# Joining a graph layer's attention and finish, giving padding rows of its own, and turning the finish's matmuls round

**Profile.** The page is one execution under the profiler, slowest core; times in us unless marked ns, Lnnn a source line. Parts: engine busy times, 40 slices in busy tenths (PEclk is TensorE's granted clock), DMA queues, the critical chain, the costliest instruction groups (busy, mean ns, idle before and its releaser), DMA issues. The chain is left out here.

```text
span 2483.4 us, 42084 instructions
## 1 busy us (share of the span) xinstructions
PE 1902.5 (77%) x12180; PEld 1397.5 (56%) x12180; DVE 1485.9 (60%) x3973; ACT 430.6 (17%) x839; POOL 1270.6 (51%) x1290
## 2 busy tenths in 40 slices
PE   6555499987766687777777777687787775999998
PEld 3242377652235586666666655585576654566665
DVE  8878477458877985686539743884358553222222
ACT  0130133047745000100010001000010001222211
POOL 2777677730027677477737773777546771000000
PEclk9999899988877898888778987797678877999999
DMA  3000000310001122121221212122214211000000
GB/s 122 1 1 2 11 10 10 115 40 0 1 18 41 48 53 51 41 53 53 53 37 52 53 53 38 52 53 54 41 42 153 53 53 19 3 0 0 0 0 10
DMA packets 56393, 92.52 MB, mean 37 GB/s; under 512 B 25917, under 2 KB 40361, under 8 KB 55498
## 3 DMA queue, kind: packets, MB, share of 16 engines
q0 software_dynamic: 40768, 63.28, 11.1%
q1 hardware_dynamic: 15498, 27.55, 3.2%
HBM read 75.38 MB, written 15.29 MB: 37 GB/s over the span
## 5 line engine op out<-in xcount | busy, mean ns | idle before, releaser
L1571 POOL DMA_INDIRECT arena<-node_rows,idx x894 | 855.0, 956 | 421.8 <-issue 199.3
L1419 PE MATMUL ps<-arena,scratch 128*128 128x145 f32 x3720 | 667.2, 335 | 183.4 <-DVE scratch L1523 91.9
L1419 PEld LDWEIGHTS ps<-arena,scratch 128*128 128x128 f32 x3720 | 574.7, 218 | 277.6 <-issue 271.6
L1523 DVE TENSOR_SCALAR scratch<-lane,rec,logits 128x128 f32<-128x128 f32 x1860 | 525.6, 362 | 278.8 <-PE ps L1419 273.4
L2023 PE MATMUL ps<-arena,h_sb 128*128 128x512 f32 (+1 forms) x720 | 255.8, 513 | 0.1
L689 POOL DMA_INDIRECT sorted_edges<-rec,idx x177 | 183.9, 1039 | 81.3 <-issue 52.7
L503 POOL DMA_INDIRECT paired_edges<-attr_part,idx x167 | 175.9, 1053 | 87.7 <-issue 50.0
L2023 PEld LDWEIGHTS ps<-arena,h_sb 128*128 128x128 f32 x720 | 135.9, 190 | 115.3 <-issue 114.8
L1376 PE MATMUL ps<-scratch,arena 128*128 128x80 bf16 x2880 | 155.1, 212 | 46.5 <-DVE scratch L1460 27.9
L1376 PEld LDWEIGHTS ps<-scratch,arena 128*128 x2880 | 139.0, 104 | 62.4 <-issue 56.2
L2109 DVE TENSOR_TENSOR arena<-ps,arena 128x512 f32<-128x512 f32 (+1 forms) x36 | 21.3, 592 | 227.0 <-PE ps L2023 227.0
(11 more groups left out here) (393 smaller groups left out, 2309.2 us busy)
## 6 DMA issues: line engine op xcount, KB each, us to landing
arena<-node_rows,idx POOLq DMA_INDIRECT x930
edge_counts<-arena SPq DMA_DIRECT2D x1, 6400.0 KB, 19.5
arena<-edge_counts SPq DMA_DIRECT2D x1, 6400.0 KB, 19.5
sorted_edges<-rec,idx POOLq DMA_INDIRECT x177
paired_edges<-attr_part,idx POOLq DMA_INDIRECT x167
node_rows<-h_sb SPq DMA_DIRECT2D x12, 192.0 KB, 2.0
sorted_edges<-rec SPq DMA_DIRECT2D x1, 2112.0 KB, 11.5
rec<-sorted_edges SPq DMA_DIRECT2D x1, 2112.0 KB, 8.0
```

Of the source, the lines that this page charges most:

```text
L1419: mm = pe.matmul(g.ps[:, bass.ds(at + hd * g.HEAD, STEP)], hot[:, c % HOTS, hd, :], ring[:, c % SLOTS, :], start=False, stop=True, skip_gr ...
L1523: last = dve.tensor_scalar(hot[:, k, hd, :], g.lane[:], g.rec[:, ch, R_DLO:R_DLO + 1], lg[:, ch, hd:hd + 1], ALU.is_equal, ALU.mult)
L1571: pool.indirect_dma_start(ring[:, ch % SLOTS, 0:D], None, g.table, bass.IndirectOffsetOnAxis(ap=g.idx[:, 0, ch:ch + 1], axis=0)).then_inc( ...
```

**Starting point.**

| what | before |
|---|---|
| median time of three runs | 2486.66 us |
| the profiled execution's own time; its span | 2485.17 us; 2483.4 us |
| granted TensorE clock, mean | 0.879 |
| TensorE, VectorE, GpSimd busy | 77%, 60%, 51% |
| gathers of the layers, L1571 | 894, mean 956 ns, with 0.30 us between two |
| GpSimd's wait ahead of the first gathers, L969 | 188.6 us |
| sums of a layer, L1419, last matmuls (second layer) | 1257.30 to 1260.06 us; the last chunk's weights loaded at 1258.73 |
| sums of a chunk some way before | gather issued at 1242.43, weights loaded at 1245.22 |
| finish matmuls L1907 and L1908, second layer | 60 pieces of 128 columns from 1271.24, ten transposes from 1281.78 |
| finish, first instruction, L1868 | 996.4 us in the first layer, 2072.9 in the fifth |
| `node_rows` store, issue to landing | 2.0 us |
| fourth network, L2023 | 40 pieces of at most 512 columns in 17.17 us |

**Task.**

```python
xw = x @ W
xj = xw[src] + edge_emb;  xi = xw[dst]
alpha = leaky_relu(sum(xi * att_i) + sum(xj * att_j))
ea = exp(alpha - segment_max(alpha, dst)[dst])
alpha = ea / (segment_sum(ea, dst)[dst] + EPS)
aggr = segment_sum(xw[src] * alpha, dst)
h = relu(aggr.mean(heads) + b)          # no relu after the fifth
```

**Patch.**

1. Both scatters get 128 spare rows, and each spare place goes to its own.
2. A record that no edge fills gets the source p + 1 (p its partition, from 0) in place of 0; such records have weight zero.
3. `attention` no longer opens a block: a layer's attention and finish are emitted into one block, and VectorE waits for the last sum on a semaphore.
4. The finish multiplies with the layer's weights as the stationary operand and up to 384 columns of transposed means as the moving one. The result is the transposed `hT`; the node rows `h` come from it by a transpose and a copy, where before `h` came first and `hT` was made from it. The matmuls of one group of tiles are placed between the transposes of the next ones, and each waits for the side copies that it reads, not for all.

```diff
-    sorted_d = nc.dram_tensor("sorted_edges", [P * NCH + 1, REC], F32).ap()
-    pairs_d = nc.dram_tensor("paired_edges", [P * NC2 + 1, PAIR], F32).ap()
+    sorted_d = nc.dram_tensor("sorted_edges", [P * NCH + P, REC], F32).ap()
+    pairs_d = nc.dram_tensor("paired_edges", [P * NC2 + P, PAIR], F32).ap()
...
             for n, rows in enumerate((g.NC2, g.NCH)):
-                dve.tensor_scalar(g.spill[:, n:n + 1], g.part[:], float(g.ODD), float(P * rows), ALU.is_gt, ALU.mult)
+                dve.tensor_scalar(g.small[:, 0, n:n + 1], g.part[:], float(P * rows - 1), None, ALU.add).then_inc(beyond, 1)
+            dve.wait_ge(beyond, 2)
+            for n in range(2):
+                dve.scalar_tensor_tensor(g.spill[:, n:n + 1], g.part[:], float(g.ODD), g.small[:, 0, n:n + 1], ALU.is_gt, ALU.mult)
...
-        dve.tensor_copy(g.idx[:, 0, :], rec[:, :, R_SRC]).then_inc(g.sources, 1)
+        empty = near[:, 0, :]
+        c.step(dve.tensor_scalar(empty, rec[:, :, R_REAL], 0.0, g.part[:, 0:1], ALU.is_equal, ALU.mult))
+        dve.tensor_tensor(g.idx[:, 0, :], empty, rec[:, :, R_SRC], ALU.add).then_inc(g.sources, 1)
...
-        with nc.Block(name=f"b2_finish_{l}") as block:
+        with nc.Block(name=f"b2_{l}") as block:
+            summed = attention(g, block, f"b2_{l}", H, F, w_l, None, g.attr_part[:, :, l * H:(l + 1) * H], 0 if l else g.ahead, l == L - 1)
...
+                dve.wait_ge(summed, g.CH)
                 dve.memset(side[:, :, AT - 1:AT], 1.0)
...
                 for n, p, e in trios:
                     dve.wait_ge(q["out"], n + 1)
-                    dve.tensor_scalar(g.h[:, p:e, :], bank[n][:, 0:(e - p) * D].rearrange("p (k d) -> p k d", d=D),
-                                      g.floor2[:, l:l + 1], None, ALU.max).then_inc(q["h"], 1)
+                    dve.tensor_scalar(g.hT[:, p * P:e * P], bank[n][:, 0:(e - p) * P], g.floor2[:, l:l + 1], None,
+                                      ALU.max).then_inc(q["hT"], 1)
...
-                for n, p, e in trios:
+                def multiply(n):
...
                     pe.wait_ge(q["rows_copied"], n + 1)
-                    pe.wait_ge(q["side_copied"], 2 * len(trios))
-                    for t in range(p, e):
-                        at = bank[n][:, (t - p) * D:(t - p + 1) * D]
-                        for hd in range(H):
-                            pe.matmul(at, meanT[:, 2 * n + hd, t - p, :], w_l[:, hd * F:(hd + 1) * F], start=hd == 0, stop=False)
-                        mm = pe.matmul(at, sideT[:, t, :], g.ew[:, l, :], start=False, stop=True)
-                    mm.then_inc(q["out"], 1)
+                    pe.wait_ge(q["side_copied"], side_ready[n])
+                    into = bank[n][:, 0:(e - p) * P]
+                    for hd in range(H):
+                        pe.matmul(into, w_l[:, hd * F:(hd + 1) * F], meanT[:, 2 * n + hd, 0:e - p, :].rearrange("p k e -> p (k e)"),
+                                  start=hd == 0, stop=False)
+                    pe.matmul(into, g.ew[:, l, :], sideT[:, p:e, :].rearrange("p k e -> p (k e)"),
+                              start=False, stop=True).then_inc(q["out"], 1)
...
+                pe.wait_ge(q["sides"], 1)
+                turn_means(0)
+                turn_means(1)
+                multiply(0)
+                turn_means(2)
+                multiply(1)
+                turn_means(3)
+                turn_back(0)
+                multiply(2)
+                turn_back(1)
+                multiply(3)
+                turn_back(2)
+                turn_back(3)
...
+                def copy_rows(n):
+                    p, e = trios[n][1:]
                     act.wait_ge(q["h_turned"], n + 1)
-                    act.copy(g.hT[:, p * P:e * P], bank[n + 4][:, 0:(e - p) * P])
+                    act.copy(g.h[:, p:e, :].rearrange("p k d -> p (k d)"), bank[n + 4][:, 0:(e - p) * D]).then_inc(q["h"], 1)
```

More of the change, by code:

```diff
@@ new lines, in _ @@
+    @block.tensor
+    def _(pe):
+        pe.wait_ge(q["folded"], 1)
+        for b in range(NB):
+            for on in (0, HALF):
+                mm = pe.matmul(bank[6][on:on + HALF, b * S:(b + 1) * S], g.hT[:, b * HALF:(b + 1) * HALF],
+                               folded, start=True, stop=True)
+        mm.then_inc(q["scores"], 1)
+        if not raw:
+            for t in range(T):
+                if t >= 4:
+                    pe.wait_ge(q["rows_copied"], t - 3)
+                pe.matmul(rows[t % 4][:, 0:HF], g.hT[:, t * P:(t + 1) * P], weights_[:, 0:HF],
+                          start=True, stop=True).then_inc(q["rows"], 1)
+        pe.sem_inc(q["masked"], 2)
+        pe.sem_inc(q["reduced"], 2)
+        pe.wait_ge(q["split"], 1)
+        with pe.Fori(0, GROUPS // 2) as i:
+            for u in range(2):
+                pe.wait_ge(q["masked"], 2 * i + u + 1)
+                for k in range(CB):
+                    c = (2 * i + u) * CB + k
+                    for part in range(3):
+                        mm = pe.matmul(bank[4 + u][:, k * H * 2 * NB:(k + 1) * H * 2 * NB], g.onehotT[:, bass.ds(c * P, P)],
+                                       scores[:, part].rearrange("p h s b -> p (h s b)"), start=part == 0, stop=part == 2)
+                mm.then_inc(q["looked"], 1)
+        pe.wait_ge(q["logits"], 1)
+        for b in range(HG):
+            tr = pe.transpose(bank[b // 4][0:GC, (b % 4) * P:(b % 4) * P + P], lg[:, (b % G) * GC:(b % G + 1) * GC, b // G], g.ident[:])
+        tr.then_inc(q["edge_rows"], 1)
+        for way, (scan, row_, carry, back) in enumerate(((q["scan0"], q["row0"], q["carry0"], q["carry0_turned"]),
+                                                         (q["scan1"], q["row1"], q["carry1"], q["carry1_turned"]))):
+            pe.wait_ge(scan, 1)
+            for n in range(G):
+                tr = pe.transpose(bank[2 + way][0:H, n * GC:(n + 1) * GC], ends[0:GC, way, n, :], g.ident[0:GC, 0:GC])
+            tr.then_inc(row_, 1)
+            pe.wait_ge(carry, 1)
+            for n in range(G):
+                tr = pe.transpose(bank[6 + way][0:GC, n * H:(n + 1) * H], rowbuf[0:H, 2 * way + 1, n * GC:(n + 1) * GC],
+                                  g.ident[0:H, 0:H])
+            tr.then_inc(back, 1)
+        pe.wait_ge(q["maxima"], 1)
+        for b in range(HG):
+            tr = pe.transpose(bank[4 + b // 4][:, (b % 4) * GC:(b % 4 + 1) * GC], M0[:, b * P:(b + 1) * P], g.ident[0:GC, 0:GC])
+        tr.then_inc(q["max_turned"], 1)
+        pe.wait_ge(q["shifted"], 1)
+        for b in range(8):
+            pe.matmul(bank[b], g.zerob[:, 0:P], g.zerob[:], start=True, stop=True, skip_group_check=True)
+        last_at = (T - 1) // PER_BANK * 512 + (T - 1) % PER_BANK * STEP
+        for r in range(0, CH, 2 * RING):
+            n = min(2 * RING, CH - r)
+            _, packed = nc.values_load_multi_w_load_instructions(
+                g.offsets[0:1, r // 2:(r + n) // 2], engines=[mybir.EngineType.PE], min_val=0,
+                max_val=(g.HEAD + 1) * last_at, skip_runtime_bounds_check_because="a sum of at most T - 1 tile widths")
+            for c in range(r, r + n):
+                pair = packed[(c - r) // 2]
+                at = nc.s_assert_within((pair >> 11) & (g.HEAD - 1) if c % 2 else pair & (g.HEAD - 1), 0, last_at,
+                                        skip_runtime_bounds_check_because="a sum of at most T - 1 tile widths")
+                pe.wait_ge(q["hots"], c + 1)
+                if raw:
+                    landed(pe, c)
+                    pe.wait_ge(q["act_side"], c // RING + 1)
+                    for hd in range(H):
+                        mm = pe.matmul(g.ps[:, bass.ds(at + hd * g.HEAD, STEP)], hot[:, c % HOTS, hd, :], ring[:, c % SLOTS, :],
+                                       start=False, stop=True, skip_group_check=True)
+                else:
+                    pe.wait_ge(q["act_side"], c + 1)
+                    mm = pe.matmul(g.ps[:, bass.ds(at, HF + H)], hot[:, c % HOTS, 0, :], msg[:, c % HOTS, :],
+                                   start=False, stop=True, skip_group_check=True)
+                mm.then_inc(q["summed"], 1)
@@ new lines, in _, with sweep @@
+    @block.vector
+    def _(dve):
+        c = Chain(dve, q["dve"])
+        dve.tensor_copy(folded, weights_[:, HF:HF + S]).then_inc(q["folded"], 1)
+        c.step(dve.memset(scores, 0.0))
+        dve.wait_ge(q["scores"], 1)
+        found = bank[6][:, 0:NB * S].rearrange("p (b s) -> p b s", b=NB)
+        if bias is not None:
+            last = dve.tensor_tensor(left[:, 0], found, bias[:, HF:HF + S].unsqueeze(1).broadcast_to([P, NB, S]), ALU.add)
+        else:
+            last = dve.tensor_copy(left[:, 0], found)
+        c.step(last)
+        ends_of = ((slice(0, HALF), 0, slice(0, H)), (slice(HALF, P), 1, slice(H, S)))
+        for n in range(3):
+            for on, side, cols in ends_of:
+                last = dve.tensor_copy(scores[on, n, :, side, :].rearrange("p h b -> p b h"), left[on, n, :, cols])
+            if n < 2:
```

(157 more changed lines are left out.)

231 lines of the change are left out of this document (29 added, 202 removed).

**Outcome.** Faster: a run takes 2.4% less time than it did.

The median fell from 2487.82 us (four runs of the kernel before) to 2426.64 us (2424.10 to 2427.81, four runs). The ratio is 0.9761, with a 95% interval of 0.9740 to 0.9782. The forecast was 2428 us, in a range of 2410 to 2448.

The account below looks back on a forecast made before the run. GpSimd's gather issue nearly fills a layer's 269 us, so shortening the gap between layers counts fully, as does the pair scatter's landing. Sum 15 + 5 x (3 + 6) = 60 us less, giving 2428 us, range 2410 to 2448.

Parts of the forecast that it names:

- the pairs' scatter: Before the layers: with a row for each place the last pair scatter lands some 3 us after issue, saving about 15 us.
- the end of the sums: End of each layer's gathers, where all-padding chunks read row 0: spread rows should give about 3 us a layer.
- the meeting between two blocks: Between a layer's sums and finish: without the block's end VectorE starts 2 us sooner in each layer.
- the finish: End of each layer: standing weights and overlap, against node rows that come last, net 4 us a layer.
- The scatter of the other list: Before the layers: the same repair shortens only GpSimd's chain, which idles for 188.6 us later, so it gives nothing.
- the turned matmuls: In the finish: 24 pieces of up to 384 columns for 60 of 128, about 6.5 us for 10.6, overlapping transposes and copies.
- The late store: In the finish: node rows come last, behind a transpose and a copy, and the store (2.0 us) waits for them.
- The way to a slower time: Late store at low TensorE clock outweighs barrier and weights by 5 us a layer, scatter not row bound: about 2500 us; slower 0.01.

Follow-up runs that it names:

- the first comparison: The whole change against the kernel before, four runs of each: median 2426.64 us against 2487.82, ratio 0.9761 (0.9740 to 0.9782).

**Why the prediction was right, and where it was not.**

The prediction said 2428 us and the kernel took 2426.6. It summed 15 us from the pairs' scatter and, for each of five layers, 3 us at the end of the sums, 2 us of the meeting between two blocks, and 4 us of the finish: 60 us. Measured were 61 in the first comparison, and 53 by the medians when both kernels were run again (2478.2 and 2425.5 us). The 25 us at the end of the sums came as sized, the scatter was somewhat larger than said, and the finish was worth less than half of what was said. That the sum came within 2 us is luck: in the traces a low clock in one finish of the kernel before, worth 8 us, fills most of the gap.

**The main cause** is that many transfers of one DMA instruction no longer go to one row of device memory, at two places where the kernel waits for them. With the joined block, this makes 43 of the 58 us that the traces show: 18.4 us in the pairs' scatter and 24.4 us at the end of the layers' sums.

**The scatter (15 us said, 18 in the traces).** 126 of the 128 places of the last pair scatter shared one row, and the list could be read back 18.7 us after its issue. With a row for each it was 3.0 us, in the kernel that had only this changed. VectorE's first pair sum came 18.0 us earlier there, and that kernel took 0.9939 of the time of before (0.9909 to 0.9969), which is 8 to 23 us. The prediction counted only the landing; with the spare rows VectorE also started 3.8 us after the list's load was issued and not 5.3. The 15.7 us of landing over 126 writes are 0.12 us each, an estimate. The Trainium skill, in "DMA: Bandwidth & Descriptors", section "Rules for kernel authors", says that for a row repeated within one scatter each duplicate's write goes out on its own and one lands. No run here shows the single writes; the queue's packets are as many with a row for each (40768). The Trainium skill, "DMA: Bandwidth & Descriptors", section "Specifications", says that transfers under 512 B are done as read-modify-write. These writes are 12 B each, but they are so with a row for each too, and land in 3.0 us; and the gathers below are slowed with rows of 512 B that are only read. So that alone is not the reason. The scatter of the other list, sorted by destination, was held in the same way, and its repair was said to be worth nothing. The load of that list moved from 540.0 to 518.4 us, but the first gathers wait for the node rows, stored at 705.0: the step held.

**The end of the sums, with the meeting of the engines (25 us said, 24.4 measured).** The last chunks of a layer are all empty, and their gathers all read row 0: 224 packets of 0.46 MB held the DMA engines for 52.7% of 16 us. With a row for each partition it was 10.1%, for the same bytes. TensorE's last sum then ended 4 us after the last gather's issue and not 7.4. What the prediction did not see is that its two terms hang together. With the sources spread alone the kernel took 0.9983 of the time of before, about 4 us of the 15 forecast for it, because the finish, in its own block, still began 7.86 us after the last gather's issue in four of five layers. With the block joined alone it was 0.9968, about 8 us. With both it was 0.9880, by the medians 25.6 us. The meeting of the engines was over at a fixed time after the last gather in these four layers, and hid what was gained ahead of it. What sets that time was not found. The profile names TensorE's sequencer as the last to come, but TensorE's last sum had ended 4 us earlier; that the time follows GpSimd's last gather points to GpSimd, which no run shows.

**The finish (20 us said, 8 measured): the step that failed.** The prediction said that the turned matmuls take 6.5 us for 10.6, at 0.43 us for 512 columns, and that they overlap the transposes and copies; net 4 us a layer. The new finish alone took 0.9968 of the time of before (0.9956 to 0.9981), and its stretch was 0.9 to 1.9 us shorter per layer at like clock. Two sizes were off. In the trace after, four pieces of 384 columns took 1.46 us (1242.36 to 1243.82), 0.365 us each and not three quarters of 0.43, which is 0.32. Each of three groups of six such pieces took 2.30 us and the single tile 0.96: 7.9 us in all. Turning the matmul saved 2.7 us of 10.5, not 4.1. The Trainium skill, "TensorE: Matmul & The Clock Gate", section "Back-to-back issue gap", says that the spacing of matmuls is set by weight load and matmul both, and in its figures few columns cost more than their share; the rows agree, with 0.18 us a piece for 128 columns (60 pieces in 10.5 us) and 0.38 for 384 (six in 2.30). And the overlap is poor: TensorE alternates between transposes and multiplies and waits 0.4 to 0.9 us for ScalarE's copies ahead of three of the four groups of multiplies. With the new finish alone the second layer's multiplies began 3.4 us sooner, and the next gather only 1.7 us sooner. The late store, which the prediction named against the change, costs little: the next gather starts 3.2 us after VectorE's last instruction of the finish, 2.9 before.

**What hid the error.** The traces show 15.5 us in the finishes of four layers, near what was forecast. Half of that is one finish of the kernel before which ran at a granted clock of 0.58 and took 31.2 us where its neighbours took 23.2. Another 3 us came with the sources spread and the block joined, the old finish unchanged: its four stretches took 89.4 us together, where four of 23.1 make 92.5, and the new finish in the whole change took 85.1. So the new finish itself is left with about 4 us of the 15.5. Another kernel with the old finish, the spare rows alone, had a finish at the low clock too (31.0 us). It came in none of the three traces of kernels that had both the sources spread and the block joined, but also in none of the three that had one of the other parts alone. So whether the change prevents it stays open. What is seen is that in the ten microseconds that begin 10 us after the last gather's issue the granted clock was 0.62 to 0.78 before, 0.92 to 1.00 after, 0.93 to 1.00 with sources and block and the old finish, and 0.71 to 0.83 with the new finish alone.

**The way to a slower time** (late store and a clock that stays low through the finish) did not come: the clock in these ten microseconds rose.

**What to carry to other kernels.**

Padding is not free when all of it points to one place: give unused scatter places and empty gather indices rows of their own, and look for it where the DMA engines' share is high and the GB/s are not. That sign marks only the gathers here: while the landing of the last pair scatter was awaited (272 to 292 us before), its queue held the engines for 2.4% of their time, and only the wait showed it. Before summing the worth of two repairs on one chain, ask whether a fixed wait lies between them, as it hides the first until it is gone itself. A total that comes out as forecast does not show that its terms do: here one was 3 us too small by the traces and one 12 too large by its own run, and a clock that fell in one stretch of the trace before filled much of the rest.

**What the runs showed of the hardware that was not expected.**

- 126 scattered writes of 12 B to one row held up their landing by 16 us, an estimated 0.12 us each. Gathers that read one row of 512 B over and over held the DMA engines five times as long as gathers of the same bytes from a row for each partition (52.7 against 10.1% of 16 us).
- The meeting between two blocks took from 0.4 us (first layer before) over 1.9 (the other layers) to 4.3 us (second and third layers with the sources spread alone) after TensorE's last sum.
- A finish of 23 us took 31 when the granted clock fell to 0.58 in it. It came in one layer each of two of the eight traces.
- The old finish, unchanged, ran at a granted clock of 0.93 to 1.00 in its ten microseconds once the sums ahead of it were no longer held up and the block was joined, and at 0.62 to 0.78 in the kernel before.
